# Order of two pairs of matmuls on TensorE: score maxima always ahead of the exponentials

**Profile.** How to read it: one execution, slowest core, us unless ns; L and a number is a source line. 1 busy time by engine, 2 the same in 40 slices (tenths; PEclk the granted TensorE clock), 3 DMA queues, 4 the chain that set the end, 5 groups by cost and what they waited for, 6 DMA issues and landing times.

```text
span 2147.9 us, 35380 instructions
## 1 busy us (share of the span) xinstructions
PE 1923.3 (90%) x11030; PEld 1255.7 (58%) x11030; DVE 1418.1 (66%) x2458; ACT 1067.3 (50%) x1661; POOL 939.5 (44%) x1022
## 2 busy tenths in 40 slices
PE   4968899999989899998989999898999989899776
PEld 3857565655756565665756556565656657565321
DVE  9547666766766666776667677666667767666641
ACT  3332554545455554645555464555546454554534
POOL 3554435354444535454444545444454543435100
PEclk7979899999999999999999999999999999999965
DMA  3001001001010100101010110101011010101010
GB/s 111 1 15 42 25 31 50 31 31 39 29 38 31 48 32 32 38 29 42 29 47 31 34 39 26 41 31 44 32 35 38 25 45 30 41 31 40 29 42 11
DMA packets 59821, 76.05 MB, mean 35 GB/s; under 512 B 13553, under 2 KB 34032, under 8 KB 59632
## 3 DMA queue, kind: packets, MB, share of 16 engines
q1 hardware_dynamic: 58864, 72.60, 9.8%
q10 hardware_dynamic: 768, 1.05, 0.2%
HBM read 13.83 MB, written 8.39 MB: 10 GB/s over the span
## 4 chain that ended last, share of the span: by engine, by line
PE 71%; DVE 10%; issue 4%; ACT 2%; SPq 1%; POOL 1%; DMA 0%; DVEq 0%; ACTq 0%; POOLq 0%
PE dense L308 11%; PE max L702 9%; PE dense L309 9%; PE dense L310 9%; PE pv L726 7%; DVE negm L1172 6%; PE exp L713 5%; PE dense L628 5%; PE dense L653 4%; PE dense L658 4%; PE dense L690 2%; PE dense L646 2%; PE dense L585 2%; SPq L441 1%; PE pv L742 1%
## 5 line engine op out<-in xcount | busy, mean ns | idle before, releaser
L1172 DVE TENSOR_REDUCE negm<-max 128x2 f32<-128x1024 f32 x512 | 625.5, 1222 | 375.4 <-PE max L702 373.1
L904 ACT ACTIVATE pe_buf<-exp 128x1024 f32<-128x1024 f32 x512 | 524.5, 1024 | 510.5 <-PE exp L713 501.8
L702 PE MATMUL max<-KS,QS 48*128 48x512 f32 x1024 | 257.9, 500 | 68.2 <-DVE negm L1172 47.3
L726 PE MATMUL pv<-pe_buf,V 128*17 128x512 f32 x2048 | 286.3, 632 | 1.9 <-ACT pe_buf L904 1.1
L702 PEld LDWEIGHTS max<-KS,QS 48*128 48x128 f32 x1024 | 98.7, 189 | 279.6 <-DVE negm L1172 144.9
L713 PE MATMUL exp<-QS,KS 50*128 50x512 f32 x1024 | 230.1, 444 | 16.6 <-ACT pe_buf L904 13.9
L1220 POOL TENSOR_TENSOR hv<-hv,rcp 128x704 f32<-128x704 f32 x64 | 88.8, 1387 | 291.5 <-DVE rcp L962 291.5
L1313 POOL TENSOR_TENSOR y<-y,fo 128x256 f32<-128x256 f32 x64 | 46.8, 731 | 334.1 <-DVE fo L1181 334.1
L308 PE MATMUL dense<-Wgu,qT 128*128 128x352 f32 x512 | 181.9, 355 | 1.1 <-DVE x L1025 1.1
L1224 POOL TENSOR_TENSOR hv<-hv,hc 128x704 f32<-128x704 f32 (+1 forms) x80 | 131.7, 1647 | 84.2 <-DVE hc L971 84.1
L309 PE MATMUL dense<-Wgu,qT 128*128 128x352 f32 x512 | 165.0, 322 | 0.0
(11 more groups left out here) (204 smaller groups left out, 3954.6 us busy)
## 6 DMA issues: line engine op xcount, KB each, us to landing
QS<-parts SPq DMA_DIRECT2D x768, 32.0 KB
KS<-parts SPq DMA_DIRECT2D x768, 32.0 KB
x<-in_L_attn_x SPq DMA_DIRECT2D x16, 512.0 KB, 4.1
out<-y SPq DMA_DIRECT2D x16, 512.0 KB, 3.0
QS<-nmT ACTq DMA_DIRECT2D x128, 8.0 KB
y<-in_L_attn_W_qkv SPq DMA_DIRECT2D x1, 768.0 KB, 8.0
pq<-in_L_ffn_w_down SPq DMA_DIRECT2D x1, 704.0 KB, 9.2
parts<-in_L_ffn_w_gate SPq DMA_DIRECT2D x1, 640.0 KB, 5.3
```

The source lines that it names most:

```text
L702: last = nc.tensor.matmul(MX[:, a, :], QS[r:r + KDATA, j, t * P:(t + 1) * P], KS[r:r + KDATA, j, :], start=True, stop=True)
L726: last = nc.tensor.matmul(PV[q:q + D + 1, :], V1[:, par, m, h, :], pe_buf[:, v % NE, :], start=(m == 0), stop=(m == T - 1))
L904: nc.scalar.activation(pe_buf[:, s:s + 2, :], EX[:, :, :], ACT.Exp, scale=D ** -0.5).then_inc(exp_done, 1)
L1172: nc.vector.tensor_reduce(negm[:, g % 2, t, a:a + 2], MX[:, :, :], AX.X, ALU.max, negate=True)\
```

**Starting point.**

- median of 3 executions: 2148.84 us (2148.1 to 2154.83)
- the profiled execution: its time: 2149.73 us
- the profiled execution: span of the trace: 2147.9 us
- mean granted TensorE clock: 0.945
- TensorE matmul busy: 1923.3 us (90%)
- VectorE busy: 1418.1 us (66%)
- ScalarE busy: 1067.3 us (50%)
- GpSimd busy: 939.5 us (44%)
- chain that ended last: TensorE 71%, VectorE 10%, issue 4%, ScalarE 2%

**Task.**

```python
# layer 0
xn = layernorm(x)
x = x + attention0(xn) + ffn_fp4(xn)        # one head of 256; feed-forward of 704 with block quantization
# layer 1
xn = layernorm(x)
q, k, v = heads(xn @ Wq.T), heads(xn @ Wk.T), heads(xn @ Wv.T)   # 16 heads of 16
q, k = rotate(q), rotate(k)
attn = softmax(einsum('bhnd,bhmd->bhnm', q, k) * D ** -0.5)
x = x + einsum('bhnm,bhmd->bhnd', attn, v) + tree_ffn(xn)
```

**Change tried.** The table of late positions becomes empty, so `maxima()` is called at the head of every position, ahead of `exp_pair` and `pv_heads`. Pairs stand at even positions alone; of the 24 entries, nine are even. Nothing else differs, on any engine.

```diff
-MAX_LAST = (3, 5, 6, 15, 19, 21, 25, 27, 29, 30, 32, 33, 36, 39, 45, 46, 47, 48, 49, 53, 55, 56, 58, 60)
+MAX_LAST = ()
```

**Estimate beforehand.** The prediction took TensorE, busy 1923.3 of 2147.9 us, to bound the kernel. A 24 us loss at position 58, less 8 at the next batch's head and 2 elsewhere, gave about 14 us: 2162 us, range 2145 to 2178 (8 in 10).

**Outcome.** Change in run time: +1.6%.

The changed kernel takes 2187.57 us (median of 4 executions, 2184.74 to 2189.53) against 2150.15 us before (4 executions, 2148.1 to 2154.83). The ratio is 1.0165, 95% interval 1.0143 to 1.0187: slower, by some 37 us.

The account below looks back on a forecast made before the run.

Parts of the forecast that it names:

- Which position, and why it waits: Position 58 should pay: its maxima find their bank still held, since VectorE's rotation comes before the maxima of position 56.
- How long it waits: At position 58 TensorE should stand from 1124.91 to 1127.52, 2.61 us instead of 1.13.
- What a batch loses by it: At position 58, exponentials and weighted sum run after the wait: about 1.5 us lost in each of 16 batches, 24 us.
- What comes back at position 0: Next batch's maxima wait for stacked queries and keys behind VectorE's unmoved rotation: five waits, 11.0 us, returning some 8 us.
- The other eight positions: Even positions besides 58: bank mostly free, waits for VectorE's maxima 2 us less to 4 us more; 2 us taken off.
- The sum: Whole kernel: 24 - 8 - 2, about 14 us slower, forecast 2162 us.
- The mechanism named for the other side: Other positions: VectorE gets maxima 0.3 to 1.4 us earlier, shortening 47.3 us of waits; about 2140 us, chance of faster 0.15.

**Why the prediction was only half right.**

The main cause: at position 58, of the 64 in a period, the maxima wait 2.61 to 2.67 us for VectorE in 15 of 16 batches, with the ready exponentials and weighted sum behind them in TensorE's order. In 14 of these 15 the granted TensorE clock falls to its lower level, so that in the batch followed in the traces the matmuls behind the wait take 9.06 us, where position 58 had 6.68 us of them before. With the old order put back at that position alone the kernel took 2140.2 us; with the new order at that position alone, 2204.0 us; with the wait kept but filled by full-size matmuls, so that the clock stayed up, 2163.3 us, against 2187.6 us for the change.

- **Which position, and why it waits: right.** The forecast was that only position 58 pays, since VectorE puts its rotation ahead of reading the maxima. Of the difference, 46.3 us lie at that position and -9.6 us at all others. With VectorE's read moved ahead of the rotation, and TensorE's order as changed, the wait was 0.49 us and the kernel took 2139.0 us.
- **How long it waits: right.** Forecast 2.61 us, measured 2.61 us.
- **What a batch loses by it: the step that failed.** The forecast priced the wait alone, about 1.5 us in each of 16 batches, 24 us, with the matmuls behind it at the speed they had. Position 58 lost 46.3 us, 2.9 us a batch: 17.8 us of it are idle time, and 28.5 us are longer matmuls, for which the sum had no term. With the same wait filled by full-size matmuls, which kept the clock at 1.00, position 58 lost 18.0 us. The wait itself was priced somewhat high, since a later wait of the same position mostly went: TensorE's for ScalarE's `hT` (L690) came to 5.9 us before and 1.6 us after. The sign of the missing term was in the trace of before. Behind the wait of 2.15 us at the head of a batch, the eight matmuls of a weighted sum took 1.59 us, and 1.05 us just ahead of it; the last row is the stretch around the slow ones, at a granted clock of 0.57 (columns: length, busy us and instructions of PE, PEld, DVE, ACT, POOL, granted clock, DMA share and rate).

```profile
1009.62 1.05 PE L726 MATMUL pv<-pe_buf,V 128*17 128x512 f32 x8
...
1016.17 1.59 PE L726 MATMUL pv<-pe_buf,V 128*17 128x512 f32 x8
```

```profile
1015.02:1017.69 2.67, 2.67 (x13) 0.65 (x12) 2.67 (x4) 1.73 (x3) 0.00 (x0) 0.57 0.12 40
```

- **What comes back at position 0: wrong.** Some 8 us were taken off, because the maxima there were thought to wait for stacked keys whose chain would not move. Those five waits were 11.0 us before and 10.4 us after. They stand at the head of periods 3, 5, 7, 9 and 11 alone, where the program's loop over two batches starts again, which none of the changes here touched; at periods 1, 13 and 15, outside the loop's returns, TensorE stands for 0.1 to 0.2 us. That the loop's head is their cause is argued from this pattern and was not tried.
- **The other eight positions: undersized.** A gain of 2 us was put down for them; with only these eight moved the kernel gained 10 us (ratio 0.9953, 0.9935 to 0.9971), though TensorE's idle time at positions 36 and 46 grew by 3.8 and 2.6 us in all. The gain lies in the last two periods, where no layer 0 work stands between the pairs: there TensorE is idle for 30.0 us instead of 35.6, and its matmuls take 90.4 us instead of 95.8 at a granted clock of 0.73 instead of 0.70. Why it arises there was not tried.
- **The sum.** 24 us for the wait, less 8 at position 0 and 2 at the other positions, gave 14 us and 2162 us; by the terms as measured it is 46.3 at position 58 and -9.6 elsewhere, 37 us. The range ended at 2178 us, below the 2187.6 us measured. The mechanism named for the other side, earlier maxima that shorten other waits by more than 58 loses, did not come: the maxima's waits for VectorE grew from 47.3 to 77.5 us, and with the old order at position 58 alone they were 45.7 us. That the kernel with the clock kept up took 2163.3 us, next to the forecast, comes of other terms than the forecast's: 18.0 us lost at position 58 and 5.3 gained elsewhere.

The Trainium skill, page "TensorE: Matmul & The Clock Gate", section "HAM oscillation — how this bites in real kernels", tells of the same pattern in another kernel: a wait for a transfer, of about 3 to 5 us there, that returns in each pass of a loop makes the engine pay for the slow start in each pass. The trace agrees on the pattern, and here a shorter wait was enough: behind 2.61 to 2.67 us the clock fell at position 58 in 14 of the 15 batches where that wait stood.

**What to carry to other kernels.**

When a change adds a wait to a busy TensorE, price two things: the wait, and the matmuls behind it at the lower clock; look in the trace of before for a wait of similar length and read how long the same matmuls took after it. Work that is ready belongs ahead of an instruction that will wait, on an engine that issues in order; and where the other engine holds the buffer only because of its own order, moving its read ahead removes the wait at the root. Here that took 2139.0 us, better than the 2150.2 us of the kernel before, but only 1.2 us less than with the old order put back at position 58 alone; so the gain is in part that of the other eight positions, and how much is this move's was not settled. Where a wait put down to "issue" comes in every second batch alone, look at the program's loop before counting on it to give time back: here five such waits gave back 0.6 of 11.0 us.

**What the runs showed of the hardware that was not expected.**

In the batch followed in the traces the granted clock of the changed kernel fell within a wait of 2.61 us (0.84 over the wait, 0.67 over the 9.06 us behind it); waits of 0.5 to 0.7 us at the same place, in the kernel before and where the wait was taken away, left it at 1.00 in the same 15 batches. Less expected: with nine added matmuls of 48 rows, so that TensorE was busy for 2.35 of 2.68 us, the clock still fell in 8 of 15 batches, and with nine of 128 rows, 2.30 of 2.86 us, in none. The stretch up to the maxima and the one behind it, with 48 rows in a batch where the clock fell, then with 128 rows:

```profile
1014.39:1017.07 2.68, 2.35 (x10) 1.58 (x9) 2.65 (x5) 2.06 (x4) 0.00 (x0) 1.00 0.00 0
1017.07:1025.09 8.02, 7.97 (x36) 5.00 (x36) 5.21 (x14) 3.26 (x5) 4.07 (x6) 0.79 0.01 2
```

```profile
1007.97:1010.83 2.86, 2.30 (x12) 1.59 (x10) 2.83 (x5) 2.24 (x4) 0.00 (x0) 1.00 0.00 0
1010.83:1017.54 6.71, 6.58 (x36) 4.32 (x37) 5.22 (x14) 3.12 (x5) 2.75 (x5) 1.00 0.01 2
```

With 48 rows TensorE was 88% busy through the wait, and the granted clock behind it was 0.79; with 128 rows it was 80% busy, and the clock stayed at 1.00. A busy share in a profile does not by itself tell that the clock stays up; what in the work makes the difference was not taken apart.
